# Parameter loads on another queue, deviations of x two tiles ahead, and some loads in another order, in an eight-core attention kernel

## What was changed

The small parameters are all issued at the start of ScalarE's program, none waiting for another, with a row buffer of its own for each of abv and abo; SyncE's queue has only x at the start. TensorE waits once for all of them, and spreads ew in one product in place of 24. The statistics of the first two tiles of x stand ahead of the parameters' arithmetic on VectorE; the bias rows are made behind the second tile. ScalarE makes the deviation of tile k + 2 behind the copy of transposed tile k. Between the two copies that write out a value tile no semaphore is waited for. On GpSimd's queue aWo, gamma, beta and the cast of wek1 follow the last value product, where wek1, gamma and beta stood before it.

The diff; the semaphores' lists are left out.

```diff
@@ -139,7 +139,7 @@
     vstage = slf(3, 6400, 384)
     ewrow = slf(3, 6784, 32)
     onesf = slf(3, 6816, 128)
-    rowf = slf(3, 7168, 1024)
+    rowf = {"abv": slf(3, 7168, 1024), "abo": slf(3, 5120, 1024)}
     bvrow = ksl[0:33, 0:1024]
     borow = ksl[0:33, 1024:2048]
     gam = bnc[:, 0:1024]
@@ -792,17 +792,13 @@
                     if i < n:
                         beside(i)
 
-        t.wait_ge(prm.sem, prm["be1"])
+        t.wait_ge(prm.sem, prm["abo"])
         t.wait_ge(idv.sem, idv["ident"])
         ipe.tell(t.transpose(pt[0][:, 0:128], vstage[:, 0:128], identf), "be1")
-        t.wait_ge(prm.sem, prm["be2"])
         ipe.tell(t.transpose(pt[1][:, 0:32], vstage[0:32, 128:256], identf[0:32, 0:32]), "be2")
-        t.wait_ge(prm.sem, prm["vecs"])
         ipe.tell(t.transpose(pt[2][:, 0:16], vstage[0:16, 256:384], identf[0:16, 0:16]), "vecs")
         t.wait_ge(ini.sem, ini["consts"])
-        for j in range(24):
-            m = t.matmul(pt[3][:, j:j + 1], onesf[0:1, :], ewrow[0:1, j:j + 1], start=True, stop=True)
-        ipe.tell(m, "ew")
+        ipe.tell(t.matmul(pt[3][:, 0:24], onesf[0:1, :], ewrow[0:1, 0:24], start=True, stop=True), "ew")
         t.wait_ge(idv.sem, idv["scal"])
         dense_section("in")
         attention("l", "in")
@@ -831,8 +827,9 @@
             for i, (kind, k) in enumerate(dense[sec]):
                 key = (sec, kind, k)
                 p = pt[i % 4]
-                if kind == "T":
-                    rstd("x", slice(k, k + 1), ("x", k))
+                if kind == "T" and k == 0:
+                    for j in range(2):
+                        rstd("x", slice(j, j + 1), ("x", j))
                 if kind == "y":
                     rstd("y", slice(k, k + 1), ("y", k))
                 if key not in dea.at:
@@ -847,9 +844,7 @@
                         s.wait_ge(ini.sem, ini["vones"])
                     dst = vaug(k, 0, 1536).rearrange("p (h r) -> p h r", r=192)
                     srcv = p[:, :].rearrange("p (h r) -> p h r", r=128)
-                    ach.mark(ach.n)
-                    s.activation(dst[:, :, 0:64], srcv[:, :, 0:64], AF.Copy).then_inc(ach.sem, 1)
-                    s.wait_ge(ach.sem, ach.n)
+                    s.activation(dst[:, :, 0:64], srcv[:, :, 0:64], AF.Copy)
                     m = s.activation(dst[:, :, 128:192], srcv[:, :, 64:128], AF.Copy)
                 elif kind == "K":
                     m = s.activation(kh[:, k * 1024:(k + 1) * 1024], p[:, :], AF.Identity, bias=k_bias(nxt, 0))
@@ -878,6 +873,8 @@
                 elif kind == "Z":
                     m = s.activation(zb[k], p[:, :], AF.Copy)
                 dea.tell(m, key)
+                if kind == "T" and k + 2 < TC:
+                    rstd("x", slice(k + 2, k + 3), ("x", k + 2))
 
         def rows(u):
 
@@ -933,6 +930,16 @@
                     fev.tell(s.activation(bnc[:, b * QW:(b + 1) * QW], pF, AF.Copy), u)
             rows(units[-1])
 
+
+        prm.tell(s.dma_start(out=ewrow[0:1, 0:18], in_=W["few"].ap().rearrange("a b -> (a b)")[None, :]), "ew")
+        prm.tell(s.dma_start(out=ewrow[0:1, 18:24], in_=W["fact"].ap()[None, :]), "act")
+        be = W["fbe"].ap().rearrange("a (c p) -> (a c) p", p=128)
+        prm.tell(s.dma_start(out=vstage[:, 0:128], in_=be[0:128, :]), "be1")
+        prm.tell(s.dma_start(out=vstage[0:32, 128:256], in_=be[128:160, :]), "be2")
+        prm.tell(s.dma_start(out=vstage[0:8, 256:384], in_=W["abq"].ap().rearrange("(c p) -> c p", p=128)), "abq")
+        prm.tell(s.dma_start(out=vstage[8:16, 256:384], in_=W["abk"].ap().rearrange("(c p) -> c p", p=128)), "abk")
+        for nm in ("abv", "abo"):
+            prm.tell(s.dma_start(out=rowf[nm][0:1, :], in_=W[nm].ap()[None, :]), nm)
         for sec in ["in", "l", 0, 1, 2, 3, 4]:
             dense_section(sec)
             attention(then[sec])
@@ -989,13 +996,12 @@
             for i, (kind, k) in enumerate(dense[sec]):
                 key = (sec, kind, k)
                 p = pt[i % 4]
-                if kind == "T" and k == 0:
-                    for tc in range(2):
-                        xn_stats(tc)
                 if kind == "T":
                     xn_tile(k)
                     if k + 2 < TC:
                         xn_stats(k + 2)
+                if kind == "T" and k == 1:
+                    bias_rows()
                 if kind == "y":
                     y_tile(k, p)
                 if kind == "K":
@@ -1048,6 +1054,15 @@
                 if kind == "pq" and k == 15 and nxt >= 2:
                     bias_columns(nxt)
 
+        def bias_rows():
+
+            v.wait_ge(ini.sem, ini["consts"])
+            v.wait_ge(prm.sem, prm["abo"])
+            for nm, row in (("abv", bvrow), ("abo", borow)):
+                chained(v.tensor_copy(row[0:1, :], rowf[nm][0:1, :]))
+                m = v.tensor_tensor(row[32:33, :], rowf[nm][0:1, :], row[0:1, :], ALU.subtract)
+            idv.tell(m, "rows")
+
         def bias_columns(c):
 
             ev = nodes[c]["ev"]
@@ -1292,6 +1307,8 @@
         v.memset(blk[0:64, 0:64], 1.0)
         v.memset(blk[64:128, 64:128], 1.0)
         idv.tell(v.tensor_scalar(identf, iot, 0.0, None, ALU.is_equal), "ident")
+        for tc in range(2):
+            xn_stats(tc)
         v.wait_ge(ipe.sem, ipe["be1"])
         v.tensor_copy(beTb[:, 0:128], pt[0][:, 0:128])
         idv.tell(v.tensor_copy(beT[:, 0:128], pt[0][:, 0:128]), "be1")
@@ -1311,17 +1328,6 @@
         chained(v.tensor_tensor(scal[:, 30:36], scal[:, 24:30], scal[:, 42:48], ALU.max))
         chained(v.tensor_scalar(scal[:, 30:36], scal[:, 30:36], -0.51, None, ALU.mult))
         idv.tell(v.tensor_tensor(scal[:, 36:42], scal[:, 2:18:3], scal[:, 18:24], ALU.mult), "scal")
-
-        v.wait_ge(ini.sem, ini["consts"])
-        for nm, row in (("abv", bvrow), ("abo", borow)):
-            v.wait_ge(prm.sem, prm[nm])
-            chained(v.tensor_copy(row[0:1, :], rowf[0:1, :]))
-            m = v.tensor_tensor(row[32:33, :], rowf[0:1, :], row[0:1, :], ALU.subtract)
-            if nm == "abv":
-                idv.tell(m, "rows0")
-            else:
-                idv.tell(m, "rows")
-
         dense_section("in")
         attention("l")
         for sec in ["l", 0, 1, 2, 3, 4]:
@@ -1378,12 +1384,12 @@
         ini.tell(g.memset(slots[:, 0:16 * 1536].rearrange("p (h r) -> p h r", r=192)[:, :, 64:128], 1.0), "vones")
         load("v", "aWk", W["aWk"].ap())
         load("x", "aWq", W["aWq"].ap())
-        cast_dram("wek1", wek_sp[1], W["fWe"].ap()[nodes[1]["ek"]])
+        g.wait_ge(dmm.sem, dmm[("in", "V0", 15)])
+        load("u", "aWo", W["aWo"].ap())
         gbd.tell(g.dma_start(out=gam, in_=W["agamma"].ap()[None, :].to_broadcast([128, D])), "agamma")
         g.wait_ge(gbd.sem, gbd["agamma"])
         gbd.tell(g.dma_start(out=bet, in_=W["abeta"].ap()[None, :].to_broadcast([128, D])), "abeta")
-        g.wait_ge(dmm.sem, dmm[("in", "V0", 15)])
-        load("u", "aWo", W["aWo"].ap())
+        cast_dram("wek1", wek_sp[1], W["fWe"].ap()[nodes[1]["ek"]])
         g.wait_ge(kmm.sem, kmm[("l", 7, 3)])
         load("v", "We0", W["fWe"].ap()[0])
         g.wait_ge(qmm.sem, qmm[("l", 7, 2)])
@@ -1450,27 +1456,7 @@
                 y.wait_ge(xbd.sem, xbd[tc - 4])
             xld[tc % 4].tell(y.dma_start(out=xs[tc % 4], in_=x_in.ap()[tc * 128:(tc + 1) * 128, :]), ("in", tc))
 
-        x_tile(0)
-        prm.tell(y.dma_start(out=ewrow[0:1, 0:18], in_=W["few"].ap().rearrange("a b -> (a b)")[None, :]), "ew")
-        y.wait_ge(prm.sem, prm["ew"])
-        prm.tell(y.dma_start(out=ewrow[0:1, 18:24], in_=W["fact"].ap()[None, :]), "act")
-        x_tile(1)
-        be = W["fbe"].ap().rearrange("a (c p) -> (a c) p", p=128)
-        y.wait_ge(prm.sem, prm["act"])
-        prm.tell(y.dma_start(out=vstage[:, 0:128], in_=be[0:128, :]), "be1")
-        y.wait_ge(prm.sem, prm["be1"])
-        prm.tell(y.dma_start(out=vstage[0:32, 128:256], in_=be[128:160, :]), "be2")
-        x_tile(2)
-        y.wait_ge(prm.sem, prm["be2"])
-        y.dma_start(out=vstage[0:8, 256:384], in_=W["abq"].ap().rearrange("(c p) -> c p", p=128)).then_inc(abqs, 16)
-        y.wait_ge(abqs, 16)
-        prm.tell(y.dma_start(out=vstage[8:16, 256:384], in_=W["abk"].ap().rearrange("(c p) -> c p", p=128)), "vecs")
-        x_tile(3)
-        y.wait_ge(prm.sem, prm["vecs"])
-        prm.tell(y.dma_start(out=rowf[0:1, :], in_=W["abv"].ap()[None, :]), "abv")
-        y.wait_ge(idv.sem, idv["rows0"])
-        prm.tell(y.dma_start(out=rowf[0:1, :], in_=W["abo"].ap()[None, :]), "abo")
-        for tc in range(4, TC):
+        for tc in range(TC):
             x_tile(tc)
         for tc in range(TC):
             b = tc % 2
```

More of the change, by code:

```diff
@@ L331, in build_nc @@
     prm = tally("params", 16)
-    for k in ["ew", "act", "be1", "be2", "vecs", "abv", "abo"]:
+    for k in ["ew", "act", "be1", "be2", "abq", "abk", "abv", "abo"]:
         prm.mark(k)
@@ L365, in build_nc @@
     idv = tally("init_dve")
```

(3 more changed lines are left out.)

## The program it belongs to

```python
xn = _layernorm(x, axis=-1)                    # x: (8, 2048, 1024) f32
def _L0_attn_ref(x, ...):                      # causal, 16 heads of 64
    q = split_heads(x @ Wq + bq)
    k = split_heads(x @ Wk + bk)
    v = split_heads(x @ Wv + bv)
    ...
    y = o @ Wo + bo                            # then layer norm, gamma, beta
def _L0_ffn_ref(inputs, ew, act_w, We, be, Wq, Wk, Wv, Wo, ln_g, ln_b):
    for c in range(6):                         # 6 nodes, each an attention of 8 heads
        q = ew[c, 0] * (nodes[in_q] @ We[eq] + be[eq])
        ...
        nodes[c] = act_w[c] * o + q
s = _L0_attn_ref(xn, ...)
g = _silu(_L0_ffn_ref(xn, ...))
return x + s * g
```

## The kernel as it stood

| | before |
|---|---|
| time, median of 3 runs | 4938.31 us (4935.45 to 5524.7) |
| profiled execution, its own time | 4945.31 us |
| its span, slowest core | 4943.8 us (cores 4911.5 to 4943.8) |
| TensorE busy | 4395.2 us, 89% |
| ScalarE busy | 2624.6 us, 53% |
| VectorE busy | 2205.7 us, 45% |
| mean granted TensorE clock, slowest core | 0.972 |

### One profiled run, no edit

One profiled execution on the slowest core, in us unless ns is written; L12 is line 12 of the kernel. 1 busy time (PEld: TensorE's weight loads), 2 busy tenths in 40 slices (PEclk: granted clock), 3 DMA queues, 4 the chain that ended last, 5 costly groups with the idle time before them and its releaser, 6 DMA issues.

```text
span 4943.8 us, 71079 instructions; the slowest of 8 cores (4911.5 to 4943.8 us)
## 1 busy us (share of the span) xinstructions
PE 4395.2 (89%) x20019; PEld 1846.3 (37%) x20019; DVE 2205.7 (45%) x4290; ACT 2624.6 (53%) x2678; POOL 160.0 (3%) x178
## 2 busy tenths in 40 slices
PE   3777779999999999999999999998999989989983
PEld 2322223434344333343343443333443434433331
DVE  2255554145541455423455324455235554255547
ACT  1266664366742667612677315677027774067763
POOL 1000000000000000000000000000000000000003
PEclk9799999999999999999999999999999999999997
DMA  6100013301214102125020342021140202300014
GB/s 119 39 1 1 1 25 66 55 14 19 33 45 77 27 14 45 27 79 88 14 48 5 75 82 43 14 44 22 52 71 14 48 3 76 66 5 5 5 31 145
DMA packets 190878, 202.86 MB, mean 41 GB/s; under 512 B 131910, under 2 KB 132086, under 8 KB 189944
## 3 DMA queue, kind: packets, MB, share of 16 engines
q0 software_dynamic: 45520, 91.24, 11.5%
q1 hardware_dynamic: 145000, 107.08, 7.8%
HBM read 234.98 MB, written 54.53 MB: 59 GB/s over the span
## 4 chain that ended last, share of the span: by engine, by line
PE 69%; ACT 13%; DVE 8%; issue 7%; DMA 1%; ACTq 1%; DVEq 0%; POOLq 0%; POOL 0%; SPq 0%
PE pt L529 12%; PE pt L605 11%; PE pt L505 10%; PE pt L645 10%; ACT att L923 9%; PE pt L658 5%; PE pt L456 5%; PE pt L448 5%; PE pt L755 3%; PE pt L536 2%; ACT lnt L892 2%; PE pt L633 2%; DVE kh L1167 1%; DVE stat L1181 1%; PE pt L599 1%
## 5 line engine op out<-in xcount | busy, mean ns | idle before, releaser
L923 ACT ACTIVATE att<-pt,negM,scal 128x1024 bf16<-128x1024 f32 x1536 | 1780.2, 1203 | 430.1 <-PE pt L605 242.1
L1202 DVE TENSOR_TENSOR prs<-att 128x512 bf16<-128x512 bf16 x1536 | 651.9, 424 | 1253.4 <-PE pt L658 838.9
L605 PE MATMUL pt<-qh,kh 128*128 128x512 bf16 x3072 | 916.5, 380 | 158.5 <-ACT att L923 156.5
L645 PE MATMUL pt<-att,slots 128*128 128x512 bf16 x3072 | 918.2, 380 | 19.1 <-issue 17.3
L658 PE MATMUL pt<-prs,ones_sq 128*128 128x512 bf16 x1536 | 580.1, 379 | 0.1
L448 PE MATMUL pt<-slots,wx 128*128 128x512 bf16 x1792 | 511.6, 391 | 6.1 <-DVE stat L1187 3.4
L605 PEld LDWEIGHTS pt<-qh,kh 128*128 128x128 bf16 x3072 | 274.8, 98 | 597.7 <-issue 334.6
L645 PEld LDWEIGHTS pt<-att,slots 128*128 128x128 bf16 x3072 | 299.5, 97 | 381.7 <-issue 68.4
L456 PE MATMUL pt<-slots,ksl 128*128 128x512 bf16 x1536 | 414.2, 378 | 0.0
L923 ACT ACTIVATE att<-pt,negM 128x1024 bf16<-128x1024 f32 (+1 forms) x320 | 309.4, 985 | 159.1 <-PE pt L633 124.0
L505 PE MATMUL pt<-wu,slots 128*128 128x512 bf16 x1280 | 324.4, 416 | 45.2 <-ACT slots L945 34.0
(11 more groups left out here) (164 smaller groups left out, 3434.9 us busy)
## 6 DMA issues: line engine op xcount, KB each, us to landing
slots<-n_sp SPq DMA_DIRECT2D x40, 512.0 KB, 13.3
wv<-fWe POOLq DMA_DIRECT2D x24, 512.0 KB, 17.4
wx<-fWq POOLq DMA_DIRECT2D x24, 512.0 KB, 10.5
wu<-fWv POOLq DMA_DIRECT2D x24, 512.0 KB, 13.7
wu<-fWo POOLq DMA_DIRECT2D x24, 512.0 KB, 10.7
n_sp<-slots SPq DMA_DIRECT2D x24, 512.0 KB, 2.6
wek_sp<-fWe POOLq DMA_DIRECT2D x5, 2048.0 KB, 28.3
wv<-fWk POOLq DMA_DIRECT2D x20, 512.0 KB, 10.9
```

The costliest lines, as they stand in the source:

```text
L605: m = t.matmul(out[:, r * 512:(r + 1) * 512], kh[:, hb * T + kc * 128:hb * T + (kc + 1) * 128], qh[:, qb * QW:(qb + 1) * QW], start=True, ...
L645: m = t.matmul(pO[ui % 2], sl(Aof[tag], kc * 1024 + h * 128, 128), a[:, r * 512:(r + 1) * 512], start=(kc == 0), stop=(kc == 15))
L923: exd.tell(s.activation(a, src, AF.Exp, bias=negM[:, ui % 2:ui % 2 + 1], scale=sc), (u, p))
L1202: prd.tell(v.tensor_tensor(prs[:, (i % 3) * QW:(i % 3 + 1) * QW], a[:, 0:QW], a[:, QW:2 * QW], ALU.add), it)
```

## On the chip

The edit saved 2.5% of the run time.

| | before | after |
|---|---|---|
| time, undisturbed runs | 4935.45 and 4938.31 us | 4812.70 to 4815.84 us (4 runs, median 4812.97) |
| ratio | | 0.9752, 95% interval 0.9739 to 0.9766 |
| profiled execution, span of its slowest core | 4943.8 us | 4811.4 us |
| first value tile starts, slowest core | 81.12 us | 28.35 us |
| last value tile ends, slowest core | 228.82 us | 101.64 us |

The kernel is faster by about 124 us, 2.5%.

A forecast was written before the change was run, and what follows sets the result against it. Only the opening, to 228.82 us, was taken to hold winnable time, all later work being TensorE-bound: start about 30 plus loop 82 ends near 112 us; 4938 - 117 = 4821, plus a few for x: 4825 us, between 4803 and 4857.

The forecast's parts named there:

- room for waits on x: Opening: a few microseconds allowed for waits on x, taking the forecast from 4821 to 4825 us.
- The main cause: Opening, to 228.82 us: parameters loaded one after another and deviations late in the tile loop; stage to end 117 us earlier.
- the term for the transposes in the loop: Loop over sixteen value tiles: transposes at 1.01 us each add another 16 us.
- the loads put behind: Loads moved later: wanted much later; wek1 may add some time only in the 4950 us case.
- The deviations: Tile loop: deviation behind an eviction on ScalarE; TensorE idles 2.91 us per transposition, products then take 5.99 us, otherwise 3.56.
- Where the tiles start: Opening: tiles can start when aWv and first x are there; first value tile at about 30 us.
- The size of the loop: Sixteen value tiles without TensorE stopping: 65 us plus 16 us of transposes, together 82 us; stage ends near 112 us.
- The value tiles: Loop: sixteen value tiles at 4.09 us each make 65 us, transposes not counted.
- The gain was kept: After the opening: all that follows is bound by TensorE and moves up whole, by 117 us.

## Afterwards

### Why the prediction was right in kind, and where its terms were off

The change saved 124 us (4937 to 4813 us), and it saved them in the opening, ahead of the causal attention. I had forecast 117 us there and set the time at 4825 us to leave room for waits on x. The main cause is double, as forecast: TensorE no longer stops before every tile of x, which also keeps its clock up (about 74 us), and the parameters, which had waited for one another and for 24 small products on TensorE, now come together (about 53 us); on the slowest cores that makes 127 us.

Three steps of the forecast failed. The one that put the number off is the term for the transposes in the loop, 16 us forecast and 7 us measured. The other two do not show in the number: what the first value tile waits for, and the loads put behind, whose move I had given no part in the gain. The errors in the loop, in the start and in the room for waits on x (9, 2 and 4 us) all lay on the same side and account, to within 3 us, for the 12 us by which the kernel came out faster than forecast.

**The deviations: right.** I had said that the deviation stood on ScalarE behind an eviction, that TensorE idled 2.9 us for it, and that this gap made the products behind it slow as well. With the deviations alone moved, the parameters left as they were, the kernel took 4866 us, 71 us less, and the value tiles took 73.7 us in place of 147.7. With the deviations alone put back, the parameters left changed, the value tiles started nearly as early as after the whole change, at 29.72 us, and the kernel took 4885 to 4898 us. With them put back and the gap filled with 12 products that nobody reads, a tile took 7.30 us in place of 10.24, at a granted clock of 1.00 in place of the 0.66 without the filling. So of the 5.70 us that each tile lost, 2.94 us were clock and 2.76 us the gap itself; over 13 tiles 38 and 36 us.

**Where the tiles start: a failed step, and the right number by luck.** I let the first value tile wait for aWv and the first x, to start at about 30 us. It started at 28.35 us, but it waited for the parameters: the last one, abo, landed at 12.81 us, and then VectorE made scalars, two normed tiles and the bias rows (about 4 us, from 22.33 to 26.35 us) ahead of the third normed tile, with which the value tiles begin. With the parameters still unwaited but on SyncE's queue among the tiles of x, abo landed 8.3 us later and the first value tile came 7.7 us later, which it would not if aWv had set its start. aWv was a close second: its last quarter was issued at 3.9 us and its slowest took 23.0 us, so that all of it lay there by 26.9 us, and in a run with wek1, gamma and beta loaded ahead of aWo again it held the first value tile up by 0.6 to 0.9 us on three cores. What made the start early is that the loads travel together; 8 of the 53 us are the queue of their own. The order of the statistics and of the bias rows on VectorE was not tried by itself; from abo's landing to the first value tile it took 15.4 us before and 15.5 us after.

**The size of the loop, the step that put the number off: 82 us forecast, 73.3 us measured.** The value tiles were right (forecast 4.09 us without transposes, measured 3.99 to 4.10). The transposes were mis-sized: I took 1.01 us each for sixteen, from the slow loop. At the higher clock they take about 0.55 us in the chain, and three of the sixteen lie before the first value tile, so 13 of them make 7 us and not 16. Against that, the first value tile took 6.1 us and not 4.1: behind a pause of 5.63 us its products took 5.55 us, about as long as in the loop before.

**The loads put behind: a step that failed unseen.** The cast of wek1 and the loads of gamma and beta went behind the last value tile. I had written that they are wanted much later and had given their move no part in the gain; a later wek1 I had counted at most as a cost. With these loads alone put back ahead, one load of x took 26.2 us, TensorE stood still for 10.1 us for want of that tile, and the stage ended 11 to 15 us later on the six cores whose clock was not reduced ahead of the stop. The move is worth that much of the 124 us, and only together with the rest: with the deviations alone moved, where these loads stood ahead too, VectorE waited 0.8 us for x in the whole stretch of value tiles. There the fifth tile of x was issued only at 71.8 us, when the cast, issued at 19.2 us, had landed, 50.7 us later. The forecast had no such loss in it because I had assumed it away, not because I had seen that the move prevents it.

**The room for waits on x: not needed.** VectorE waited 8.7 us in all for x, but two tiles ahead, and TensorE never stopped for it in the value tiles.

**The gain was kept.** What follows the opening took 4715 us before and 4710 us after on the slowest cores; nothing downstream gave it back. A small rest stays open: where the deviations alone were put back, the stage ended anywhere from 158 to 174 us on the eight cores, because on some tiles the clock came up in spite of the gap, for a reason that no run shows; the parts therefore add up only to within some 15 us.

### What to carry to other kernels

A wait of 3 us in front of each tile of work can cost twice on TensorE: read the granted clock of the stretch beside the idle time, and look for the producer that stands on an in-order engine behind work of a later stage. Small loads that wait for one another on a busy DMA cost one landing each, 3 to 15 us here, so issue them together and wait once. When a stretch is made to start earlier, list the transfers that it will now meet, since one that was harmless beside the old schedule may stand in the way of the new one.

### What the runs showed of the hardware that was not expected

- Filling idle time of TensorE with products that nobody reads shortened the kernel's stage from 166 to 139 us: granted clock 0.66 without them, 1.00 with them, from 85 to 125 us.
- A 4 KB load took 8.2 us on ScalarE's queue, which had only small loads, and 14.1 us on SyncE's behind four loads of 512 KB, on a DMA that was busy nearly all the time.
- A 512 KB load of x took a median of 8.7 us after the change and up to 26.2 us while a 2 MB cast from memory to memory and a broadcast stood on another queue; the cast itself took 71.2 us from issue to landing there, and 23.0 us after the change, when it no longer met x.
